# Graph attention on one core: VectorE's own-term steps behind the second scans, denominator steps between operations on run ends

### What does this kernel compute?

```python
def gat_conv(x, src, dst, W, att_src, att_dst, bias, n_nodes):
    h = (x @ W).reshape(n_nodes, Hh, Cc)              # 4 heads of 64
    a_src = (h * att_src).sum(-1)
    a_dst = (h * att_dst).sum(-1)
    alpha = leaky_relu(a_src[src] + a_dst[dst])
    m = jax.ops.segment_max(alpha, dst, num_segments=n_nodes)
    e = jnp.exp(alpha - m[dst])
    denom = jax.ops.segment_sum(e, dst, num_segments=n_nodes)
    w = e / jnp.clip(denom, 1e-16)[dst]
    out = jax.ops.segment_sum(w[:, :, None] * h[src], dst, num_segments=n_nodes)
    return out.reshape(n_nodes, Hh * Cc) + bias
...
x = x + gat(layernorm(x))          # two layers, relu between
x = x + moe_ffn(layernorm(x))
```

### Which lines change?

The four own steps of window b-1, which stood from the first alpha operation on (the first waits for kept_ok), now stand behind the second scans, the last behind the peak. The three small operations on the denominator leave the quotient and stand before, between and behind the two operations that write the run ends into G. In layer 1 the quotient's last operation is no longer waited for at once: the wait and the signal epi_done come behind the first product.

```diff
-                    def quotient(b, half, q, s=s, l=l):
-
-                        acc = kept_acc
+                    def own_sum(i, b, s=s, l=l):
                         es, den = self_s[:, 3, :], self_s[:, 4, :]
-                        dve.wait_ge(s["sexp_ok"], b + 1)
-                        c = ch.do(vec.scalar_tensor_tensor(den, es, 2.0, acc[:, D:HW], ALU.mult, ALU.add))
+                        if i == 0:
+                            dve.wait_ge(s["sexp_ok"], b + 1)
+                            return ch.do(vec.scalar_tensor_tensor(den, es, 2.0, kept_acc[:, D:HW], ALU.mult, ALU.add))
+                        if i == 1:
+                            return ch.do(vec.tensor_scalar(den, den, 1e-16, None, ALU.max))
+                        return ch.do(vec.reciprocal(den, den))
+
+                    def quotient(b, half, q, c, s=s, l=l):
+
                         if l == 0 and not (isinstance(b, int) and b == 0):
                             dve.wait_ge(s["feat_ok"], b)
-                        ch.after(c)
-                        c = ch.do(vec.tensor_scalar(den, den, 1e-16, None, ALU.max))
                         dve.wait_ge(s["hs_ok"], b + 1)
-                        c1 = ch.do(vec.scalar_tensor_tensor(num[:], hs[:], 2.0, acc[:, 0:D], ALU.mult, ALU.add))
-                        ch.after(c)
-                        c = ch.do(vec.reciprocal(den, den))
+                        c1 = ch.do(vec.scalar_tensor_tensor(num[:], hs[:], 2.0, kept_acc[:, 0:D], ALU.mult, ALU.add))
...
+                        ch.after(c)
                         ch.after(c1)
                         dve.sem_inc(s["acc_read"], 1)
-                        ch.after(c)
...
                         if l == 0:
                             m.then_inc(s["sum_ok"], 1)
-                        else:
-                            link(m)
-                        dve.sem_inc(s["epi_done"], 1)
+                            dve.sem_inc(s["epi_done"], 1)
+                            return ch.n
+                        return ch.do(m)
...
                         ca = ch.do(vec.tensor_tensor(alpha[:, 0:T, :], g[:, :, D:HW], a_dst, ALU.add))
-                        if later:
-                            co = own_step(0, b - 1, p, r_old)
...
                         ca = ch.do(vec.scalar_tensor_tensor(alpha[:, 0:T, :], alpha[:, 0:T, :], SLOPE, alpha[:, 0:T, :], ALU.mult, ALU.max))
-                        if later:
-                            ch.after(co)
-                            co = own_step(1, b - 1, p, r_old)
                         dve.wait_ge(s["back_done"], b + 1)
                         vec.tensor_copy(vF[:, :, 0], p_back[:, 0:HEADS])
                         c = ch.do(vec.tensor_copy(vB[:, :, T], p_back[:, HEADS:2 * HEADS]))
-                        if later:
-                            ch.after(co)
-                            co = own_step(2, b - 1, p, r_old)
...
                         c = scans()
                         if later:
-                            ch.after(co)
-                            own_step(3, b - 1, p, r_old)
+                            co = own_step(0, b - 1, p, r_old)
                         if more:
                             onehots(p, 7, 8)
...
                         c = ch.do(vec.tensor_tensor(top, top, a_self, ALU.max))
                         if later:
+                            co = own_step(1, b - 1, p, r_old)
...
                         c = ch.do(vec.tensor_tensor(top, top, a_dst, ALU.add))
                         if later:
+                            ch.after(co)
+                            co = own_step(2, b - 1, p, r_old)
...
                         c = ch.do(vec.scalar_tensor_tensor(peak[:, 0:T, :], top, SLOPE, top, ALU.mult, ALU.max))
+                        if later:
+                            ch.after(co)
+                            own_step(3, b - 1, p, r_old)
...
+                        if later:
+                            c = own_sum(0, b - 1)
                         vec.tensor_tensor(g[:, :, HW:HW + HEADS], peak[:, 0:T, :], run_end[q][:].unsqueeze(2).to_broadcast([P, T, HEADS]), ALU.mult)
+                        if later:
+                            ch.after(c)
+                            c = own_sum(1, b - 1)
                         vec.tensor_copy(g[:, :, HW + HEADS], run_end[q][:])
                         if later:
-                            quotient(b - 1, half - 1 + q, p)
+                            ch.after(c)
+                            c = own_sum(2, b - 1)
+                            c_x = quotient(b - 1, half - 1 + q, p, c)
                         dve.wait_ge(s["exp_ok"], b + 1)
...
                             if l == 1 and later:
-                                if count:
-                                    ch.after(count)
+                                ch.after(count if count else c_x)
+                                if i == 0:
+                                    dve.sem_inc(s["epi_done"], 1)
                                 count = own_norm(i, b - 1, p)
```

More of the change, by code:

```diff
@@ L1605, in _ @@
                             ch.after(c)
-                    quotient(NC - 1, (NC - 1) // 2, last_q)
+                    for i in range(3):
+                        c = own_sum(i, NC - 1)
+                        ch.after(c)
+                    c_x = quotient(NC - 1, (NC - 1) // 2, last_q, c)
                     if l == 1:
+                        ch.after(c_x)
+                        dve.sem_inc(s["epi_done"], 1)
                         for i in range(9):
```

### What does the profiler show before the change?

The page is one execution under the profiler, slowest core; times in us unless marked ns, Lnnn a source line. Parts: engine busy times, 40 slices in busy tenths (PEclk is TensorE's granted clock), DMA queues, the critical chain, the costliest instruction groups (busy, mean ns, idle before and its releaser), DMA issues.

```text
span 4896.1 us, 105681 instructions
## 1 busy us (share of the span) xinstructions
PE 3972.7 (81%) x26695; PEld 2893.5 (59%) x26695; DVE 3926.4 (80%) x19858; ACT 1821.0 (37%) x3888; POOL 3087.1 (63%) x3284
## 2 busy tenths in 40 slices
PE   8688888888888888867777777777777777779999
PEld 6455555555555555545555555555555555569998
DVE  8577777778787777768888888888888888867777
ACT  7333333333333333323333333333333333334444
POOL 6677777777777777747777777777777777500000
PEclk9778888788888887877777777777777777789999
DMA  7444444444444444435555555555555555434342
GB/s 210 127 125 123 122 124 122 124 122 124 122 125 122 124 122 124 123 84 135 142 139 134 138 135 142 134 138 134 137 134 138 140 134 137 119 90 99 85 100 72
DMA packets 390661, 614.85 MB, mean 126 GB/s; under 512 B 129378, under 2 KB 283477, under 8 KB 390289
## 3 DMA queue, kind: packets, MB, share of 16 engines
q0 software_dynamic: 151200, 425.98, 34.0%
q1 hardware_dynamic: 239105, 185.62, 13.8%
HBM read 527.81 MB, written 83.63 MB: 125 GB/s over the span
## 4 chain that ended last, share of the span: by engine, by line
PE 53%; DVE 30%; issue 11%; ACT 2%; POOL 2%; DMA 1%; DVEq 1%; SPq 0%; ACTq 0%; POOLq 0%
PE p_acc L819 32%; DVE onehot_b L1351 4%; DVE G L1569 3%; PE p_expand L809 3%; PE p_acc L907 3%; PE p_acc L812 3%; PE p_st L903 3%; PE p_rows L780 2%; DVE x L1419 2%; DVE num L1419 2%; POOL G L653 2%; PE p_xt L907 1%; PE p_h L907 1%; ACT kept_acc L1038 1%; PE p_expand L903 1%
## 5 line engine op out<-in xcount | busy, mean ns | idle before, releaser
L653 POOL DMA_INDIRECT G<-table,src_w x3150 | 3004.9, 954 | 1107.3 <-issue 954.4
L819 PE MATMUL p_acc<-G,onehot 128*128 128x265 f32 x6300 | 2002.9, 465 | 116.8 <-DVE G L1569 116.3
L819 PEld LDWEIGHTS p_acc<-G,onehot 128*128 128x128 f32 x6300 | 1344.3, 228 | 587.3 <-DVE G L1569 295.7
L1569 DVE TENSOR_TENSOR G<-G,p_h 128x512 f32<-128x512 f32 (+1 forms) x1680 | 1026.6, 643 | 16.4 <-DVE x L1419 13.0
L740 PE MATMUL p_st<-ident_b,onehot_b 128*128 128x128 bf16 x3150 | 327.8, 264 | 563.5 <-DVE onehot_b L1351 563.3
L1351 DVE TENSOR_SCALAR onehot_b<-node_iota_b,dloc 128x128 bf16<-128x128 bf16 x3150 | 714.6, 266 | 0.1
L740 PEld LDWEIGHTS p_st<-ident_b,onehot_b 128*128 128x128 bf16 x3150 | 236.1, 118 | 673.8 <-issue 361.6
L989 ACT COPY onehotT<-p_st 128x1024 bf16<-128x1024 bf16 (+1 forms) x420 | 397.8, 947 | 96.0 <-PE p_st L740 95.1
L751 PE MATMUL p_expand<-parts_q,onehotT 128*128 128x8 bf16 x9450 | 321.8, 169 | 82.7 <-ACT onehotT L989 82.1
L998 ACT CAST onehot<-onehot_b 128x1920 fp32r<-128x1920 bf16 x210 | 375.0, 1786 | 0.0
L1031 ACT COPY pick<-chunk_base 128x2 f32 (+1 forms) x210 | 40.5, 193 | 897.9 <-PE p_acc L819 897.9
(11 more groups left out here) (301 smaller groups left out, 6911.1 us busy)
## 6 DMA issues: line engine op xcount, KB each, us to landing
G<-table,src_w POOLq DMA_INDIRECT x3150
hself<-table SPq DMA_DIRECT2D x210, 132.0 KB, 2.4
table<-hout SPq DMA_DIRECT2D x105, 132.0 KB, 2.0
x_d<-x SPq DMA_DIRECT2D x105, 128.0 KB, 2.8
xn_d<-xn SPq DMA_DIRECT2D x105, 128.0 KB, 2.9
xT_d<-hT SPq DMA_DIRECT2D x105, 128.0 KB, 4.1
xres<-in_x SPq DMA_DIRECT2D x104, 128.0 KB, 3.0
G<-xT_d SPq DMA_DIRECT2D x25, 500.0 KB, 6.9
```

The costliest lines, as they stand in the source:

```text
L653: pool.indirect_dma_start(out=G[r][:, t, 0:HWX], out_offset=None, in_=tables[l], in_offset=bass.IndirectOffsetOnAxis(ap=src_w[q][:, t:t + ...
L819: m = pe.matmul(p_acc[q][:, 0:GW], onehot[q][:, t, :], G[r][:, t, :], start=(t == 0), stop=(t == T - 1))
L1569: vec.tensor_tensor(hv, hv, p_weight[:, t0:t1, :].unsqueeze(3).to_broadcast([P, t1 - t0, HEADS, C]), ALU.mult).then_inc(s["prod_ok"], 1)
```

### How fast was the old version?

| | |
|---|---|
| time before, median of 3 | 4909.97 us (4906.53 to 4916.92) |
| profiled execution | 4897.89 us, span 4896.1 us |
| PE busy | 3972.7 us (81%) |
| DVE busy | 3926.4 us (80%) |
| ACT busy | 1821.0 us (37%) |
| POOL busy | 3087.1 us (63%) |
| granted TensorE clock, 400 to 2200 us (layer 0) | 0.81 of full |
| granted TensorE clock, 2300 to 4300 us (layer 1) | 0.75 of full |
| chain that ended last | PE 53%, DVE 30%, issue 11%, ACT 2%, POOL 2% |

### What happened to the run time?

The kernel now needs 0.9% less time.

The changed kernel takes 4867.76 us (median of 4 runs, 4864.2 to 4869.88) against 4911.41 us for the kernel before on the same chip: a ratio of 0.991, 95% interval 0.9893 to 0.9927, so 36 to 53 us less. The profiled executions took 4897.89 us before and 4864.2 us after: 33.7 us apart where the medians are 43.7 us apart, so what is read from the two profiles accounts for that much.

The account below looks back on a forecast made before the run. A window was taken to run through VectorE's steps, ScalarE's copies and exponentials, TensorE's spreading products and thirty slow product matmuls. Savings of 28 us in layer 0 and 10 us in layer 1, 38 us together, gave 4872 us, range 4825 to 4930.

Parts of the forecast that it names:

- The wait that goes and the work that returns: VectorE, layer 0: carries and scans fill the 2.01 us wait, about 1.2 us net; the last own step comes 0.65 us later.
- ScalarE's chain takes most of it: Layer 0: exponential and scalings delay ScalarE's one-hot copies, so TensorE's products start near 1518.25 instead of 1518.52 us.
- 0.27 us times 104 windows in layer 0: TensorE's products in layer 0 start 0.27 us sooner in each of 104 windows, so the layer wins 28 us.
- 0.1 us times 104 in layer 1: Layer 1: only 0.73 us of wait to fill, 0.05 to 0.1 us won, odd run-row waits gone; 10 us in all.
- The strongest way to the other side: ScalarE's chain longer or TensorE's faster clock later: 0.3 us a window over 208 windows, 4970 us at worst, 4940 more likely.
- The other half: ScalarE's chain behind the late own step comes out 0.2 us longer than counted.

### Why was the prediction right on the time and wrong on where it comes from?

Measured 4867.76 us, forecast 4872 us in 4825 to 4930 us. That the total came out is luck: two errors cancelled. Layer 0 was to win 28 us and won nothing, layer 1 was to win 10 us and won 35.

**Main cause.** In layer 1 (2058.8 us before, 2023.4 us after, from the first to the last copy of the sums) each window's first product of TensorE had waited some 0.6 us for VectorE's own first product, which stood behind the carries, the second scans and the quotient (57.7 us of such waits in 1900 us). The own-term steps made VectorE wait for the copy of the last window's sums ahead of work that doesn't need it, and the denominator steps made the quotient longer. After the change VectorE's first product comes 0.62 us sooner (5.88 instead of 6.50 us after the copy of the sums) and no longer holds TensorE. In five windows of six, the ordinary ones, the window is 0.46 us shorter (19.23 to 18.77 us). The own steps moved alone make it 0.35 us shorter, the denominator steps and the later x signal alone 0.41 us: each part takes the same wait away, and the second adds little. In device time the parts gave 0.9913 (0.988 to 0.9946) and 0.9941 (0.9925 to 0.9958) against 0.991 (0.9893 to 0.9927) for both; in these profiles the windows at the turn of the loop took back 13 of the second part's 30 us in layer 1, being 0.9 us longer than before, and added 13 us to the first part's 26 us, being 0.9 us shorter. Of the 0.46 us, 0.17 us are the earlier start of the products, 0.11 us fewer waits for the run rows, and 0.17 us are half of 0.34 us less at the low clock. Why the time at the low clock fell no run shows.

**The wait that goes and the work that returns: right.** In layer 0 the wait of 2.01 us for the copied sums was to be filled by the carries and scans. It is 0.33 us now. The last own step was to come 0.65 us later; in the mean it ends 0.74 us later in layer 0 (2.59 us after the copy, 1.85 us before).

**ScalarE's chain takes most of it: right, and shown; its size partly by luck.** ScalarE runs the self-loop's exponential and scalings ahead of the one-hot copies, so the late last step was to hold the copies, the spreading products and then TensorE, and leave only 0.27 us of VectorE's 0.8 us in layer 0. The first product starts 0.29 us sooner (6.97 to 6.68 us) while VectorE's starts 0.69 us sooner (6.24 to 5.55 us). With ScalarE's first one-hot copy put ahead of the self-loop's term, the start moved from 7.09 to 6.63 us in layer 1 and that layer took 21 us less. The 0.27 us came nearer than its terms. The start of the peak less 1.4 us plus 0.2 us is 1513.98 us and not near 1513.9 us, and no row gives the 1.4 us; the step came 0.74 us later and not 0.65 us. Against that, 0.20 us pass between ScalarE's two copies in the window shown, where 0.35 us of exponentials were counted.

**0.27 us times 104 windows in layer 0: the step that failed.** The start came sooner, the layer didn't get shorter: 1968.1 us before and after. A sooner start was taken for a shorter window without asking what else repeats once a window. GpSimd issues 15 gathers of 0.955 us, 0.305 us apart, back to back: 18.9 us, and the window was 18.93 us already. None of its pauses in this layer is longer than 0.32 us, so it never stood waiting for a buffer. What TensorE gained at the start VectorE then stood waiting for gathered rows (191.9 us in 1700 us, in every window), and TensorE for the run rows behind them (0.03 to 0.29 us a window). With the change in layer 0 alone the kernel took 0.9986 of the time before, where the forecast's 28 us would be 0.994. With the start moved by another 0.39 us, by ScalarE's copy put first, the layer still took 1968.2 us. One gather fewer in each window shortened the layer by 15 us, to 1952.7 us, and even then the change gained only 3 us: the products started 0.23 us sooner, but 0.49 us more of them ran at the low clock (4.27 and 4.76 us), where half is lost, and the low clock of a whole window lasted 6.83 and 6.82 us.

**0.1 us times 104 in layer 1: mis-sized by 3.5.** The windows there were 19.9 us long, a whole microsecond above the gathers, and the gain can be cashed. It was to be 0.05 to 0.1 us at the start and little besides. Measured are 0.16 us at the start (7.25 to 7.09 us), which is 17 us over the layer, and 0.18 us in the product stage: 0.08 us less of waits for run rows, 0.07 us from less low clock (5.21 to 5.07 us, halved), and a rest. The start was mis-sized because the sum took it from single windows: the wait for the copied sums was 0.73 us in the one read and 1.06 us in the mean of layer 1, and the old start stood 0.6 us behind the end of the spreading products there, more room than the 0.26 us of layer 0's window (0.42 us in its mean). The product stage's share was put at 0.1 us at most. How much of it is VectorE running ahead, and how much is the clock falling otherwise in time, no run here tells apart; with the own steps moved alone it was divided otherwise (low clock 4.19 us, waits 0.65 us, and much the same layer time of 2022.7 us).

**The strongest way to the other side** was that TensorE, idle for longer ahead of the products, gets its faster clock later, and loses 0.3 us a window. The granted clock has two levels in all these profiles, 0.5 and 1.0, that is 1.2 and 2.4 GHz. The Trainium skill, page "TensorE: Matmul & The Clock Gate", section "What's actually happening", names the same two. With 15 gathers the low level took 4.34 us of the product stage before and 4.32 us after in layer 0, and 5.21 and 5.07 us in layer 1. So the change paid nothing more for the clock there. More of the product stage did run at the low clock in layer 0 once a gather was left out (4.27 and 4.76 us), though TensorE then started sooner and not later. The other half, that ScalarE's chain would come out 0.2 us longer, didn't come about: the start came 0.29 us sooner in layer 0.

### What carries over to other kernels?

Before a saving per window is multiplied by the number of windows, lay the window's length beside each engine's own work per window with the issue gaps in: an engine whose pauses are all alike and short (here GpSimd, 0.3 us before every gather, at 63% busy), and whose work with these pauses is as long as the window, is the pace, and what is saved elsewhere turns into waits for it. The chain that ended last need not show it: it held 2% of GpSimd before the change. When work is moved out from behind a wait, follow it to the other engines that use its result in program order: here VectorE gained 0.6 to 0.7 us and TensorE 0.16 to 0.29 us, until the third engine's order was changed too. Two changes that relieve the same gate don't add. And where windows of two kinds alternate, compare each kind for itself: the total of a layer mixed 75 windows that repeat within 0.06 us with 15 that vary by some us.

### What did the hardware show beyond that?

A sooner start of TensorE's work was not a sooner end: with 14 gathers, the first product moved 0.23 us ahead and the low clock kept its 6.8 us a window, so the window's mean length stayed at 18.8 us, in two alternating lengths of about 18.2 and 19.35 us. In layer 1, one window in six takes about 23.5 us in both kernels (23.45 us before, 23.56 us after), with VectorE idle by 3.2 to 4.2 us for nothing that the profile names, at the turn of the loop that holds six windows. Such a window's product stage ran at the low clock for as little as 2.9 us, and the window then took about 22 us, or for 9 us and more, and it took 24 to 25 us, with values between. What decides between them, and what VectorE stands for, no run here shows.
